# Eight-core attention-and-gate kernel: the staged q, k and gate weights laid out by the host as contiguous 512 KB pieces

## What was changed

Before, each block of 512 weight columns lies in DRAM as 128 rows of 16 KB, and a piece is one quarter of the columns of each row: 128 runs of 4 KB, one every 16 KB. After it, the host writes each piece as a block of its own, so that its 128 rows of 4 KB follow one another without a gap. The destination in SBUF, the bytes, the order of all lists and the waits are the same. The v weights get a tensor of their own, with the rows of 16 KB that they had; the projection weights are as before.

```diff
-    wqkv_d = nc.dram_tensor("wqkv", [6, 128, 8 * 512], F32, kind="ExternalInput").ap()
+    wqk_d = nc.dram_tensor("wqk", [4, 4, 128, 2 * 512], F32, kind="ExternalInput").ap()
+    wv_d = nc.dram_tensor("wv", [2, 128, 8 * 512], F32, kind="ExternalInput").ap()
...
-    wffnT_d = nc.dram_tensor("wffnT", [2, 128, 8 * 512], F32, kind="ExternalInput").ap()
+    wffnT_d = nc.dram_tensor("wffnT", [2, 4, 128, 2 * 512], F32, kind="ExternalInput").ap()
...
             c = slice(j * 1024, (j + 1) * 1024)
             if name == 'stq':
-                return wqkv_d[n][:, c], wqkv[n][:, c]
-            return wffnT_d[n][:, c], wfs[n][:, c]
+                return wqk_d[n][j], wqkv[n][:, c]
+            return wffnT_d[n][j], wfs[n][:, c]
...
-                        gpsimd.dma_start(out=wqkv[4 + h][:, :], in_=wqkv_d[4 + h]).then_inc(v_loaded[h], 16)
+                        gpsimd.dma_start(out=wqkv[4 + h][:, :], in_=wv_d[h]).then_inc(v_loaded[h], 16)
...
+def in_pieces(w):
+
+    return np.ascontiguousarray(w.reshape(-1, 128, 4, 2 * 512).transpose(0, 2, 1, 3))
...
-    wffnT = in_blocks(np.asarray(L0_ffn_weight, dtype=np.float32).T)
+    wqk = in_pieces(wqkv[:4])
+    wffnT = in_pieces(in_blocks(np.asarray(L0_ffn_weight, dtype=np.float32).T))
...
-            "wqkv": wqkv, "wproj": wproj, "wffnT": wffnT,
+            "wqk": wqk, "wv": wqkv[4:], "wproj": wproj, "wffnT": wffnT,
```

## The computation

```python
xn = layernorm(x)
q, k, v = split(xn @ W_qkv)              # 16 heads of 64
q, k = layernorm(q), layernorm(k)        # over each head, times gamma plus beta
attn = softmax((q * 8 / 64) @ k.T)       # within a window of 64 tokens
s = (attn @ v) @ W_proj + b_proj
g = silu(xn @ sign(W_ffn).T)
y = x + s * g
```

## The kernel as it stood

| what | value |
|---|---|
| time, median of 3 runs | 346.46 us (346.04 to 346.56) |
| profiled execution, its own time | 347.8 us |
| span of the slowest core (core 1) in it | 346.1 us |
| spans of the eight cores | 340.6 to 346.1 us |
| granted TensorE clock, all cores | 0.997 to 1.000 |
| TensorE busy | 302.9 us, 88% of the span |
| VectorE, ScalarE, GpSimd busy | 68%, 56%, 31% |
| DMA, whole span | 53.76 MB, mean 155 GB/s |
| DMA, first 90 us | 19.48 MB, mean 216 GB/s |

### One profiled run, no edit

The page is one execution under the profiler, slowest core; times in us unless marked ns, Lnnn a source line. Parts: engine busy times, 40 slices in busy tenths (PEclk is TensorE's granted clock), DMA queues, the critical chain, the costliest instruction groups (busy, mean ns, idle before and its releaser), DMA issues.

```text
span 346.1 us, 7806 instructions; the slowest of 8 cores (340.6 to 346.1 us)
## 1 busy us (share of the span) xinstructions
PE 302.9 (88%) x2424; PEld 141.0 (41%) x2424; DVE 236.4 (68%) x384; ACT 194.8 (56%) x371; POOL 108.4 (31%) x101
## 2 busy tenths in 40 slices
PE   0009989798998999999998999999999998999994
PEld 0005433343554444444444444444444443444441
DVE  1148167598957878688476959394958777598634
ACT  0526564877885385453557475656657473665620
POOL 0008457483000264515600223223140502402253
PEclk9999999999999999999999999999999999999999
DMA  7999999829995758887597966556565647266533
GB/s 123 299 209 273 192 267 285 292 87 164 165 133 104 119 158 140 168 184 167 179 212 84 138 183 115 144 124 139 135 146 136 143 77 101 46 153 85 132 91 122
DMA packets 80600, 53.76 MB, mean 155 GB/s; under 512 B 70576, under 2 KB 72624, under 8 KB 80048
## 3 DMA queue, kind: packets, MB, share of 16 engines
q1 hardware_dynamic: 79984, 49.07, 63.3%
q0 software_dynamic: 576, 4.19, 7.4%
HBM read 29.92 MB, written 8.39 MB: 111 GB/s over the span
## 4 chain that ended last, share of the span: by engine, by line
PE 73%; DMA 14%; SPq 3%; issue 3%; DVE 3%; POOL 2%; ACT 2%; DVEq 0%; ACTq 0%; POOLq 0%
PE P_A L680 68%; DMA s_bf<-wffnT 6%; DMA at_sb<-wqkv 5%; PE P_C L705 2%; PE P_C L736 2%; SPq L282 1%; POOL wqkv_sb L363 1%; DMA PT_sb<-E_sb 1%; SPq L291 1%; DMA qT_sb<-qkn 1%; DVE qkn L416 1%; DVE wmean_sb L477 1%; ACT sq_sb L531 0%; PE P_T L689 0%; POOL wmean_sb L360 0%
## 5 line engine op out<-in xcount | busy, mean ns | idle before, releaser
L680 PE MATMUL P_A<-wqkv_sb,xnT 128*128 128x512 bf16 x768 | 173.8, 379 | 5.4 <-DVE sumsq L405 1.7
L680 PEld LDWEIGHTS P_A<-wqkv_sb,xnT 128*128 128x128 bf16 x768 | 72.6, 98 | 91.7 <-issue 8.0
L372 POOL TENSOR_TENSOR s_bf<-s_bf,g_sb 128x512 bf16<-128x512 bf16 x30 | 35.8, 1193 | 184.7 <-DVE s_bf L471 157.7
L405 DVE TENSOR_REDUCE sumsq<-sq_sb 128x8 f32<-128x512 f32 x64 | 43.4, 679 | 41.1 <-ACT sq_sb L531 35.6
L680 PE MATMUL P_A<-wfs_sb,xnT 128*128 128x512 bf16 x256 | 59.7, 383 | 3.0 <-DVE qkn L416 3.0
L680 PE MATMUL P_A<-wproj_sb,at_sb 128*128 128x512 bf16 x256 | 58.2, 379 | 0.0
L531 ACT ACTIVATE sq_sb<-P_A 128x512 f32<-128x512 f32 x64 | 37.8, 592 | 26.9 <-PE P_A L680 23.8
L416 DVE TENSOR_TENSOR qkn<-P_A,rstd 128x512 bf16<-128x512 f32 x64 | 43.4, 681 | 2.6 <-ACT rstd L543 2.5
L680 PEld LDWEIGHTS P_A<-wfs_sb,xnT 128*128 128x128 bf16 x256 | 24.3, 99 | 31.9 <-issue 5.0
L680 PEld LDWEIGHTS P_A<-wproj_sb,at_sb 128*128 128x128 bf16 x256 | 24.9, 98 | 29.9
L378 POOL TENSOR_TENSOR x_sb<-s_bf,x_sb 128x512 f32<-128x512 bf16 x30 | 35.2, 1174 | 3.7
(11 more groups left out here) (57 smaller groups left out, 212.8 us busy)
## 6 DMA issues: line engine op xcount, KB each, us to landing
x_sb<-x SPq DMA_DIRECT2D x16, 512.0 KB, 4.3
y<-x_sb SPq DMA_DIRECT2D x15, 512.0 KB, 3.0
stage<-wffnT SPq DMA_DIRECT2D x5, 512.0 KB, 12.1
stage<-wqkv SPq DMA_DIRECT2D x4, 512.0 KB, 21.7
wqkv_sb<-wqkv POOLq DMA_DIRECT2D x2, 1024.0 KB, 13.7
wproj_sb<-wproj POOLq DMA_DIRECT2D x2, 1024.0 KB, 19.2
v_sb<-v_sb SPq DMA_DIRECT2D x32, 64.0 KB, 2.1
kT_sb<-wqkv SPq DMA_DIRECT2D x3, 512.0 KB, 15.1
```

The source lines that it names most:

```text
L372: ins = gpsimd.tensor_tensor(out=s_bf[t % 2][:, c], in0=s_bf[t % 2][:, c], in1=g_sb[t % NG][:, c], op=ALU.mult)
L405: return vector.tensor_reduce(out=sumsq[t % RS][:, i * 8:(i + 1) * 8], in_=sq_sb[slot_sq[(g, t)]][:, :].rearrange("p (h d) -> p h d", d=64 ...
L680: ins = tensor.matmul(out=P_A[bank_a[(n, t)]][:, :], lhsT=src[:, k * 128:(k + 1) * 128], rhs=w[:, k * 512:(k + 1) * 512], start=(k == 0), ...
```

## Timing with the edit

The kernel now needs 1.2% less time.

| what | before | with the change |
|---|---|---|
| time, median of 4 runs | 346.25 us | 342.31 us (341.26 to 343.09) |
| ratio to before | | 0.9878, 95% interval 0.9847 to 0.9910 |
| profiled execution, its own time | 347.8 us | 342.89 us |
| spans of the eight cores | 340.6 to 346.1 us | 335.9 to 339.8 us |

The account below looks back on a forecast made before the run. The prediction took weight transfers to bound the first 62 us. Three per cent of 38.6 us of landings is 1.2 us, some lost to fixed orders, so 346.46 - 1.0 = 345.5 us, between 342.8 and 347.2.

Parts of the forecast that it names:

- the price of a contiguous source: Strided stretches from 50 to 62 us moved 274 GB/s, the token-load stretch 283: about 3%, or 1.2 us of landings.
- which landings count: In the first 62 us, two landings of 17.30 and 21.30 us make 38.6 us of the chain that sets the end.
- The reason given for a gain: In the loading, a packet's time holds a wait at the memory, which the address pattern may shorten; 1.0 us taken off.
- Slower by new collisions: Pieces in separate regions collide differently at the memory; one critical landing comes 5% later (1.1 us): 347.6 us, chance 0.20 for slower.
- other traffic whatever the stride: Likeliest rival: the loading wait comes from other cores' and queues' traffic; time stays at 346.4 us, chance 0.35 for the same.

## Review

### Why the prediction was wrong

The prediction was 345.5 us (342.8 to 347.2), a gain of 1.0 us. The direction was right; the measured 342.31 us lies below the range, and the gain was four times what was forecast.

**The main cause.** The staged pieces were read as 4 KB runs that lay 16 KB apart, and this pitch held the transfers at less than half of the rate: 140 GB/s from 7 to 10 us, with the DMA engines 94% busy, against 313 GB/s with contiguous pieces (means of the eight cores). Eight transfers of 512 KB, five of them such pieces, stand in front of what the first norm needs. They got through faster, TensorE's first work came at 22.26 instead of 26.21 us (means again), and the end moved with it: 342.31 instead of 346.25 us. That it was the pitch was shown by a kernel whose pieces stayed strided and only got a gap of 4 KB after each row of 16 KB: 0.9894 of the time before, first work at 22.55 us. With only the tensors split, and the pitch kept, the kernel took 0.9998 of it.

**The step that failed: the price of a contiguous source.** The prediction took the token loads as a sample of contiguous reads, found that they landed no sooner than a strided piece in the same queue (15.5 and 14.3 us) and moved only 3% more (283 against 274 GB/s), and put 3% on the landings, 1.2 us; 3.95 us came off. But that sample was not clean. The two loads were issued right behind the strided piece, and the times of landing show all three in flight together until 71 us. What was measured was the queue. After the change the same transfers show it, although the token loads were not touched:

```profile
x_sb<-x SPq DMA_DIRECT2D x2, 512.0 KB, 9.0
PT_sb<-wqk SPq DMA_DIRECT2D x1, 512.0 KB, 6.1
```

(DMA issues in the stretch 51 to 60 us, time to landing last.) The tokens land in 9.0 us instead of 15.5, as the pieces ahead of them come faster.

A cleaner sample stood in the trace of the kernel before: core 1 moved 138 GB/s from 7 to 10 us, 415 from 13 to 16 and 200 from 16 to 20, and all eight cores 403 to 425 from 13 to 16. Counted in bytes by order of issue, an estimate, the second and third token tile pass from 12.9 to 15.4 us on the mean, with strided weight pieces before and behind them; VectorE took up the second tile at 15.95 us on core 1. So the contiguous loads came at two to three times the rate of the strided ones, not 3% faster. (The contiguous weights reached 313 GB/s, not 415; why was not tested.) The prediction had the stretch from 4 to 7 us with its 130 GB/s in view and read the swing rightly as a wait that the addresses may shorten; that this wait is at the memory was not shown. It then priced it from the late stretches, where the loss was smaller: from 54 to 58 us the eight cores moved 272 GB/s on the mean before and 333 after.

**The second step that failed: which landings count.** The prediction multiplied its 3% by the two landings of 17.30 and 21.30 us in the chain of waits, which ended at 30.1 and 60.6 us on core 1. By then TensorE was at work, and a landing that a chain passes through is not thereby a microsecond of the total. From 24 us on the pieces came faster too (mean of the cores from 40 to 56 us: 293 before, 322 GB/s after), yet the time from the first transposition to that of the fifth tile fell only from 65.26 to 64.94 us. The loss lay before TensorE's first work. Contiguous gate pieces alone, a third of the bytes but four of the first eight transfers, took the ratio to 0.9886, as much as the whole change.

**What held.** Bytes, packets and instructions were the same; the loading bound the start; a microsecond saved ahead of TensorE was about a microsecond of the total. The reason given for a gain held too: the time of a packet depends on the addresses. In all eight kernels of this document the span less the first transposition was 315.2 to 316.7 us on the mean of the cores, while the first transposition itself lay between 22.26 and 26.55 us. The fit is not exact: with q and k alone contiguous TensorE started 1.36 us earlier and the kernel took 2.4 us less (1.5 to 3.4), and why was not found.

**The rivals.** Slower by new collisions did not happen. That the wait came from other traffic whatever the stride is refuted by the gap: the traffic was the same, only the pitch was not.

**What the small constants did not do.** The trace named a constant of 1 KB, needed by the first norm, as what ScalarE waited for. Issued behind two large transfers instead of eight, it left the kernel before at 0.9981 (0.9950 to 1.0013) of its time: the next large transfer in the queue became the wait, and TensorE started only 0.9 us earlier, at 25.29 us. The wait there was for the volume in front. In the changed kernel the same move gained nothing either (0.9880 of the time before, against 0.9878); there VectorE's norm of the first tile took 1.17 to 2.18 us instead of 0.81, for a cause not tested.

**Padding or a contiguous layout.** The Trainium skill, page "DMA: Bandwidth & Descriptors", section "Latency and other measured facts", has a row on the pitch of rows in HBM at large powers of two, measured on copies between HBM tensors, which advises a few KiB of padding (4 KiB restored the full rate there) or a contiguous layout. Both remedies agree with the runs here. That row of the Trainium skill shows the loss at pitches of megabytes and almost none at 512 KiB; here 16 KB already cost half of the rate, so the measurement decides. Why this pitch is slow inside the memory was not tested.

### What to carry to other kernels

When DMA engines are busy but the bytes per second swing at equal packet sizes, look at the pitch of the runs in DRAM: here a gap behind each row, or a contiguous piece, doubled the rate. Price loading where the first engine still has nothing to do, and be wary of a sample transfer that shares its queue with what is to be compared. And when a small transfer is what an engine waits for, ask what stands in front of it before moving it.

### What was not expected of the hardware

A pitch of 16 KB between runs of 4 KB took the transfers from 7 to 10 us down to 140 GB/s (before) and 145 (with the split tensors), means of eight cores, and a pitch of 20 KB gave 289, nearly the 313 GB/s of the contiguous pieces. The busy share of the DMA engines was 0.94 to 1.02 on the mean in these four kernels, so it told nothing of the loss.
